# One-instruction bank evacuation, spreads by transposes, and an unsplit value product in a two-layer conditioned transformer kernel

## The chip, the cores and the metric

The kernel runs on one core of a Trainium2 chip. The metric is the device time of one execution in microseconds. The time of the kernel before is the median of three runs.

## The reference

The input x is 8 batches of 512 tokens by 512 features, with a 128-wide condition per batch. Two layers follow each other. In the first, attention with 16 heads of 32 features and then a SwiGLU with 2048 hidden features each take an RMS norm that the condition scales and shifts, and each result is scaled by a factor per batch and feature before it is added to x. The second layer is a GELU-gated layer whose hidden values are rounded to 8 bits per token and whose down weights are rounded to -1, 0, 1.

```python
x = x + a_alpha * _attention(_ada_rmsnorm(x, t, attn_gamma_w, attn_beta_w), W_q, W_k, W_v, W_o)
f_alpha = (t @ ffn_alpha_w.T)[:, None, :]
return x + f_alpha * _swiglu(_ada_rmsnorm(x, t, ffn_gamma_w, ffn_beta_w), gate_w, hidden_w, out_w, out_b)
...
def _swiglu(x, gate_w, hidden_w, out_w, out_b):
    return jax.nn.silu(x @ gate_w.T) * (x @ hidden_w.T) @ out_w.T + out_b
...
scale = cond @ norm_w.T + 1.0
h = x * (scale[:, None, :] * jax.lax.rsqrt(ms + EPS))
val, gate = jnp.split(h @ up_w.T, 2, axis=-1)
h = val * jax.nn.gelu(gate, approximate=False)
hq = h + jax.lax.stop_gradient(act_quant(h) - h)
y = hq @ wq.T
return y + x
```

## The kernel before

The work is done in 24 tiles of one batch each (features on partitions, 512 tokens along a row): eight tiles of attention (stage A), eight of SwiGLU (stage B), eight of the GELU layer (stage C). The result of A goes to memory as x1, that of B as x2. Most products are made of a high and a low part of each operand, so that one product is three matmuls per block of 128 features. Each engine has its own program, written out by hand as a list of waits and instructions; nothing else orders the work.

In stage A (`pe_A`, `act_A`, `dve_A`) a tile is 64 units, 4 groups of 16: a unit is one head and 128 queries. Slot n of TensorE's list holds the score product of unit n (L404), the four transposes of unit n - 3 (L427), and what is spread over the slots by tables: `PROJECT` says how many of the 12 matmuls of a query or key projection (L349) stand in each of 8 slots, `VALUE_PARTS` which part of the value product (L458) of the 8 units before. VectorE takes the maximum of the scores (L409) and copies every second unit's transposes out of the bank (L441); ScalarE does the exponential (L420) and copies the others (L439). The score product of unit n waits for the exponential of unit n - 3. The last 8 units' value product of a tile runs in one piece behind the loop.

The norm of the next tile is made beside each tile. GpSimd squares and adds (L236, L244), TensorE sums over features (`norm_sum`, L250), VectorE starts the reciprocal root and GpSimd refines it by small operations on a 128x4 tile `nrm` (L274 to L280). To spread the 512 token factors over all partitions GpSimd multiplies an identity by them (`rdiag`, L282) and TensorE multiplies a tile of ones by that (`norm_rows`, L287); ScalarE copies the result out of the bank (L292). In stage A the sum stands in slot 5 and the spread in slot 11 of 64, both in the bank of the odd units' transposes, and slot 12's transposes wait for ScalarE's copy. In B and C they stand before and after step 11 of 16.

In stage B a step is one block of 128 hidden features: `gate_up`, `value_up` (L715), and `out_product` (L741) of the step before. At the end of a tile VectorE evacuates four banks (`dve_B`, L841 and L844). In stage C the scale of the 8-bit rounding is spread in the same way as the norm, by two diagonals that VectorE makes (`scales`, L1002 and L1004) and two products (L904 and L907); the tile's outputs wait for the second through ScalarE's copy `fac` (L948).

```python
VALUE_PARTS = ((0, 0), (0, 0), (0, 0), (0, 2), (0, 0), (2, 4), (0, 0), (0, 0))
PROJECT = (3, 3, 3, 0, 0, 0, 0, 3)
```

## Time and profile before

| | |
|---|---|
| median of three runs | 2896.01 us (2891.96 to 2896.26) |
| profiled execution | 2898.66 us, of it span 2896.9 us |
| TensorE, VectorE, ScalarE, GpSimd busy | 97%, 58%, 48%, 19% of the span |
| attention tile | about 110 us, SwiGLU tile 132 to 136 us, GELU tile 108 to 110 us |
| DMA | 163.11 MB, mean 56 GB/s |

Busy shares are means over stages. Durations in timeline rows are of single instructions or of a run of equal ones; since matmuls are pipelined, the time that one costs is read from start to next start, as the chain of waits shows it, and not from its own duration.

### The profile page before, as it was taken

The page shows a single profiled execution, that of the slowest core. Times are in us where ns is not written, and L with a number is a line of the kernel's source. Part 1 is how long each engine was busy: PE and PEld are TensorE (multiplying, and loading weights), DVE is VectorE, ACT ScalarE, POOL GpSimd, SP SyncE. Part 2 cuts the span into 40 slices and gives each one's busy share as a digit, 9 for nine tenths or more (in the row PEclk, how much of TensorE's full clock was granted, in tenths as well). Part 3 has the DMA queues.
Part 4 walks back from the last instruction along what each step waited for, and adds up shares of the span by engine and source line. Part 5 has one row for each costly group of instructions (what it writes and reads, how often), then busy time and mean ns, then how long its engine had stood idle before and what let it go on. Part 6 is the DMA issues. An engine that isn't in the chain of part 4 may idle for free.

```text
span 2896.9 us, 42408 instructions
## 1 busy us (share of the span) xinstructions
PE 2820.3 (97%) x14776; PEld 2204.9 (76%) x14826; DVE 1672.6 (58%) x2486; ACT 1377.4 (48%) x2592; POOL 560.5 (19%) x666
## 2 busy tenths in 40 slices
PE   7999999999999999999999999999999999999997
PEld 5777777777776878787888788888777777777774
DVE  4866866866867353535343544445666566566566
ACT  4866866866866343433344343434433433334331
POOL 2211211211211030202112120303213213213100
PEclk9999999999999999999999999999999999999999
DMA  5323323323325110101010100031101011011001
GB/s 169 83 78 106 81 74 97 94 74 89 99 76 177 71 52 0 51 0 51 0 51 0 51 14 36 25 134 51 44 29 44 0 44 43 0 44 44 0 30 44
DMA packets 51756, 163.11 MB, mean 56 GB/s; under 512 B 8608, under 2 KB 8608, under 8 KB 41888
## 3 DMA queue, kind: packets, MB, share of 16 engines
q1 hardware_dynamic: 51616, 161.26, 18.1%
q8 instruction: 86, 1.41, 0.2%
q14 instruction: 54, 0.44, 0.0%
HBM read 85.73 MB, written 25.17 MB: 38 GB/s over the span
## 4 chain that ended last, share of the span: by engine, by line
PE 80%; issue 12%; DVE 4%; POOL 3%; ACT 0%; DMA 0%; POOLq 0%; DVEq 0%; ACTq 0%; SPq 0%
PE bank L715 35%; PE bank L741 12%; PE bank L427 7%; PE bank L349 6%; PE bank L404 5%; PE bank L458 4%; PE bank L364 3%; PE bank L508 3%; PE bank L875 2%; DVE xr L844 1%; POOL ss L244 1%; PE bank L287 1%; DVE ytmp L841 1%; PE bank L250 1%; POOL sq L236 1%
## 5 line engine op out<-in xcount | busy, mean ns | idle before, releaser
L715 PE MATMUL bank<-h,up 128*128 128x512 f32 x6144 | 1477.7, 397 | 25.2 <-DVE hid L964 12.1
L715 PEld LDWEIGHTS bank<-h,up 128*128 128x128 f32 x6144 | 1157.5, 189 | 292.9 <-issue 16.5
L420 ACT ACTIVATE P<-bank,negmax 128x512 f32<-128x512 f32 x512 | 352.6, 690 | 146.6 <-DVE negmax L409 142.1
L409 DVE TENSOR_REDUCE negmax<-bank 128x1 f32<-128x512 f32 x512 | 350.0, 685 | 115.9 <-PE bank L404 111.7
L732 ACT ACTIVATE act<-bank 128x512 f32<-128x512 f32 x256 | 152.3, 595 | 486.4 <-PE bank L715 356.2
L741 PE MATMUL bank<-hidden,dn 128*128 128x512 f32 x1536 | 368.1, 389 | 0.0
L771 DVE TENSOR_TENSOR prod<-bank,act 128x512 f32<-128x512 f32 x128 | 88.5, 691 | 464.4 <-PE bank L715 464.4
L741 PEld LDWEIGHTS bank<-hidden,dn 128*128 128x128 f32 x1536 | 288.5, 188 | 60.6 <-issue 0.4
L427 PE MATMUL bank<-ident,P 128*128 128x128 f32 x2048 | 308.8, 273 | 3.2 <-DVE PT L441 1.7
L274 POOL TENSOR_TENSOR nrm<-nrm 128x4 f32<-128x4 f32 x72 | 29.9, 415 | 1449.3 <-DVE nrm L264 1445.5
L427 PEld LDWEIGHTS bank<-ident,P 128*128 128x128 f32 x2048 | 253.5, 141 | 59.0 <-issue 6.0
L941 ACT ACTIVATE act<-hid 128x512 f32<-128x512 f32 x128 | 80.9, 632 | 390.1 <-DVE hid L964 390.1
L763 ACT ACTIVATE hidden<-prod 128x512 fp32r<-128x512 f32 x128 | 80.9, 632 | 311.2 <-DVE prod L771 311.2
L404 PE MATMUL bank<-QK 96*128 96x512 f32 x512 | 227.3, 445 | 0.2 <-ACT P L420 0.2
L964 DVE TENSOR_TENSOR hid<-bank,act 128x512 f32<-128x512 f32 x128 | 88.0, 688 | 231.7 <-PE bank L715 210.3
L709 DVE TENSOR_TENSOR up<-rawB,up 128x1024 fp32r<-128x1024 f32 x128 | 167.1, 1306 | 93.4 <-ACT up L705 93.4
L349 PE MATMUL bank<-h,wq 128*128 128x512 f32 x720 | 220.2, 417 | 0.0
L709 DVE TENSOR_TENSOR up<-rawC,up 128x1024 fp32r<-128x1024 f32 x128 | 167.7, 1310 | 64.6 <-ACT up L705 64.6
L441 DVE COPY PT<-bank 128x512 f32<-128x512 f32 x256 | 174.2, 680 | 5.5 <-PE bank L427 5.5
L309 POOL TENSOR_TENSOR h<-xn,h 128x512 fp32r<-128x512 f32 x92 | 119.0, 1294 | 267.9 <-ACT h L305 265.7
L296 POOL TENSOR_TENSOR xn<-xn,ss 128x512 f32<-128x512 f32 x92 | 133.1, 1476 | 176.3 <-ACT ss L292 176.3
L439 ACT ACTIVATE PT<-bank 128x512 f32<-128x512 f32 x256 | 152.5, 596 | 17.7 <-PE bank L427 17.2
(108 smaller groups left out, 2844.7 us busy)
## 6 DMA issues: line engine op xcount, KB each, us to landing
QK<-stage SPq DMA_DIRECT2D x384, 128.0 KB, 2.3
xn<-x SPq DMA_DIRECT2D x24, 1024.0 KB, 4.9
xr<-x SPq DMA_DIRECT2D x24, 1024.0 KB, 4.8
x<-xr SPq DMA_DIRECT2D x16, 1024.0 KB, 3.9
rawB<-wB SPq DMA_DIRECT2D x16, 768.0 KB, 5.5
rawC<-wC SPq DMA_DIRECT2D x16, 512.0 KB, 3.3
out<-xr SPq DMA_DIRECT2D x7, 1024.0 KB, 3.9
rawD<-wD SPq DMA_DIRECT2D x8, 512.0 KB, 5.7
```

The source lines that it names most:

```text
L296: dve.tensor_tensor(xn[:, kt], xn[:, kt], ss[:, :], ALU.mult).then_inc(s_xm, 1)
L349: mm = pe.matmul(bank[PJ_BANK[i]][:, :], wq[:, a, which, kt, 128 * FEATS[g]:128 * FEATS[g] + 128], h[:, 0, c, kt], start=(k == 0), stop=(k ...
L404: pe.matmul(bank[S_BANK[n % 3]][:, :], QK[:, g % 2, 0, hh, 128 * qt:128 * qt + 128], QK[:, g % 2, 1, hh], start=True, stop=True).then_inc( ...
L409: dve.reduce_max(negmax[:, n:n + 1], bank[S_BANK[n % 3]][:, :], AX.X, negate=True).then_inc(s_nm, 1)
L420: act_.activation(P[:, n % 4], bank[S_BANK[n % 3]][:, :], ACT.Exp, bias=negmax[:, n:n + 1], accum_out=sums[:, n // UN % 2, c:c + 1]).then_ ...
L427: mm = pe.transpose(bank[T_BANK[n % 2]][:, 128 * kt:128 * kt + 128], P[:, n % 4, 128 * kt:128 * kt + 128], ident[:, :])
L439: eng.activation(to, src, ACT.Copy).then_inc(s_evA, 1)
L441: eng.tensor_copy(to, src).then_inc(s_evV, 1)
L709: dve.tensor_tensor(up[:, p, 1], raw[:, j, 0:2 * D], up[:, p, 0], ALU.subtract).then_inc(s_ul, 1)
L715: mm = pe.matmul(bank[to][:, :], up[:, p, a, D * half + 128 * kt:D * half + 128 * kt + 128], h[:, par, c, kt], start=(k == 0), stop=(k == 11))
L732: act_.activation(act[:, p], bank[G_BANK][:, :], func).then_inc(s_act, 1)
L741: mm = pe.matmul(bank[Y_BANK[m]][:, :], dn[:, p, a, 128 * m:128 * m + 128], hidden[:, p, c], start=(first and k == 0), stop=(last and k == 2))
```

## The change

SwiGLU's output banks are evacuated by one VectorE instruction: bank times the factor per feature, plus xr. The bias is brought in earlier: the product of bias and factor, `fbias`, is made once in the head, and ScalarE adds it to xr in four instructions behind step 10 of each SwiGLU tile. TensorE's wait for free banks is moved to the new instruction.

The spreads no longer go through diagonals. `replicate` transposes, for each of four blocks of 128 tokens, the 128x1 column of factors read 128 times with stride zero, into the bank: four transposes in place of one product with ones. It serves the norm (GpSimd's `rdiag` is gone) and both token factors of stage C (VectorE's two diagonals are gone, one multiplication of a 128x4 tile by 127 is added).

In attention the value product of 8 units stands in one piece in slot 4 of 8, instead of two halves in slots 3 and 5, and the projections are spread differently.

```diff
-VALUE_PARTS = ((0, 0), (0, 0), (0, 0), (0, 2), (0, 0), (2, 4), (0, 0), (0, 0))
-PROJECT = (3, 3, 3, 0, 0, 0, 0, 3)
+VALUE_PARTS = ((0, 0), (0, 0), (0, 0), (0, 0), (0, 4), (0, 0), (0, 0), (0, 0))
+PROJECT = (2, 2, 2, 2, 0, 2, 2, 0)
...
+        def replicate(pe, at, v):
+
+            for c in range(KT):
+                mm = pe.transpose(bank[at][:, 128 * c:128 * c + 128], v[:, c:c + 1].to_broadcast([128, 128]),
+                                  ident[:, :])
+            return mm
...
-            pool.wait_ge(s_nt, 12 * T + 12)
-            pool.tensor_tensor(rdiag[:, :, :], EYE, spread(r), ALU.mult).then_inc(s_rd, 1)
...
-            pe.wait_ge(s_rd, T + 1)
-            pe.matmul(bank[at][:, :], ones[:, :], rdiag[:, :, :].rearrange("p c q -> p (c q)"),
-                      start=True, stop=True).then_inc(s_nb, 1)
+            pe.wait_ge(s_nt, 12 * T + 12)
+            replicate(pe, at, nrm[:, 2]).then_inc(s_nb, 1)
...
             if after0:
-                at_least(pe, s_y, KT * t)
+                at_least(pe, s_xo, KT * t)
...
+                if j == 10:
+                    act_.wait_ge(s_xr, 16 * (T + 1))
+                    act_.wait_ge(s_modv, 4)
+                    for m in range(KT):
+                        act_.activation(xr[:, m], xr[:, m], ACT.Identity,
+                                        bias=fbias[:, t, m:m + 1]).then_inc(s_xb, 1)
...
+            dve.wait_ge(s_xb, KT * (t + 1))
             for m in range(KT):
-                at_least(dve, s_xo, KT * t + m)
-                dve.tensor_scalar(ytmp[:, :], bank[Y_BANK[m]][:, :], bo[:, m:m + 1], mod(t, F_A, m),
-                                  ALU.add, ALU.mult).then_inc(s_y, 1)
-                dve.wait_ge(s_y, KT * t + m + 1)
-                dve.tensor_tensor(xr[:, m], xr[:, m], ytmp[:, :], ALU.add).then_inc(s_xo, 1)
+                dve.scalar_tensor_tensor(out=xr[:, m], in0=bank[Y_BANK[m]][:, :], scalar=mod(t, F_A, m),
+                                         in1=xr[:, m], op0=ALU.mult, op1=ALU.add).then_inc(s_xo, 1)
...
-                    pe.wait_ge(s_sc, 6 * (t - 1) + 5)
-                    pe.matmul(bank[C_BANK][:, :], ones[:, :], diag[0][:, :, :].rearrange("p c q -> p (c q)"),
-                              start=True, stop=True).then_inc(s_bs, 1)
-                    pe.wait_ge(s_sc, 6 * (t - 1) + 6)
-                    pe.matmul(bank[N_BANK][:, :], ones[:, :], diag[1][:, :, :].rearrange("p c q -> p (c q)"),
-                              start=True, stop=True).then_inc(s_bf, 1)
+                    pe.wait_ge(s_sc, 5 * (t - 1) + 5)
+                    replicate(pe, C_BANK, ascale[:, 1]).then_inc(s_bs, 1)
+                    replicate(pe, N_BANK, afac).then_inc(s_bf, 1)
...
-                dve.wait_ge(s_sc, n + 4)
-                dve.scalar_tensor_tensor(out=diag[0][:, :, :], in0=EYE, scalar=127.0, in1=spread(ascale[:, 0]),
-                                         op0=ALU.mult, op1=ALU.mult).then_inc(s_sc, 1)
-                dve.tensor_tensor(diag[1][:, :, :], EYE, spread(afac[:, :]), ALU.mult).then_inc(s_sc, 1)
+                dve.wait_ge(s_sc, n + 3)
+                dve.tensor_scalar(ascale[:, 1], ascale[:, 0], 127.0, None, ALU.mult).then_inc(s_sc, 1)
...
+            dve.tensor_tensor(fbias[:, :, :], mods[:, :, F_A * KT:F_A * KT + KT],
+                              bo[:, :].rearrange("p (o m) -> p o m", o=1).to_broadcast([128, B, KT]),
+                              ALU.mult).then_inc(s_modv, 1)
```

TensorE's list in stage A at slots 11 and 12 of a tile, before. L404 is the score product, L427 the transposes, L287 the spread of the norm factors, L458 the value product:

```order
L404 MATMUL bank<-QK 128x512
L58 REGISTER_ALU
L427 MATMUL bank<-ident,P 128x128 x4
L286 REGISTER_ALU
L287 MATMUL bank<-rdiag,ones 128x512
L58 REGISTER_ALU
L458 MATMUL bank<-PT_72,V 32x256
L458 MATMUL bank<-PT_73,V 32x256
```

The same place in the changed kernel, whose line numbers are lower by three (L401 score, L424 transposes, L346 projection, L455 value product; L220 is the transpose in `replicate`):

```order
L401 MATMUL bank<-QK 128x512
L58 REGISTER_ALU
L424 MATMUL bank<-ident,P 128x128 x4
L346 MATMUL bank<-h,wq 128x512 x2
L284 ISA
L220 MATMUL bank<-ident,nrm 128x128 x4
L400 REGISTER_ALU
L401 MATMUL bank<-QK 128x512
L523 REGISTER_ALU
L424 MATMUL bank<-ident,P 128x128 x4
L58 REGISTER_ALU
L455 MATMUL bank<-PT_72,V 32x256
```

The first half of the value product stood between the spread and slot 12's score product and transposes; now it comes behind them, and two projection matmuls stand ahead of the spread. L523 is where the wait for ScalarE's copy of the spread belongs, before the transposes of slot 12.

VectorE's list at the end of a SwiGLU tile, before; L709 is the split of the next weights, L841 and L844 the evacuation of one bank (three more such pairs follow, and then the next tile's first product, L771):

```order
L709 TENSOR_TENSOR up<-rawB,up 128x1024
L838 REGISTER_ALU
L58 REGISTER_ALU
L841 ISA
L841 TENSOR_SCALAR ytmp<-bank,bo,mods 128x512
L843 REGISTER_ALU
L844 TENSOR_TENSOR xr<-xr,ytmp 128x512
```

And in the changed kernel (three more of L844 follow, and then the product, L768):

```order
L706 TENSOR_TENSOR up<-rawB,up 128x1024
L841 REGISTER_ALU
L842 ISA
L844 ISA
L844 SCALAR_TENSOR_TENSOR xr<-bank,mods,xr 128x512
```

Eight 128x512 instructions ahead of the next tile's product became four.

## Rows read from the trace of the kernel before

**Rows 1.** The page, part 1: busy time and share of each engine.
```profile
PE 2820.3 (97%) x14776; PEld 2204.9 (76%) x14826; DVE 1672.6 (58%) x2486; ACT 1377.4 (48%) x2592; POOL 560.5 (19%) x666
```

**Rows 2.** TensorE's waits: waiter and releaser, us in total, times, longest.
```profile
PE bank L715 <- DVE hid L964: 12.1, 7, 1.9
...
PE bank L715 <- DVE prod L771: 10.5, 6, 1.9
PE bank L287 <- POOL rdiag L282: 7.4, 8, 3.1
...
PE bank L250 <- DVE PT L441: 2.5, 8, 0.4
```

**Rows 3.** Chain of waits, attention, slots 11 to 12: start us, us, what.
```profile
512.82 0.23 PE bank L404
...
513.50 0.86 PE bank L287 x2
514.36 1.00 PE bank L458 x16
515.36 0.43 PE bank L404
515.79 0.44 PE bank L427 x4
```

**Rows 4.** Chain of waits, attention, end of the tile before.
```profile
479.10 1.86 PE bank L458 x32
480.96 1.12 PE bank L364 x4
```

**Rows 5.** Timeline of ScalarE, slot 11: start us, us, engine, line, operation, out<-in.
```profile
514.03 0.68 ACT L420 ACTIVATE P<-bank,negmax 128x512 f32<-128x512 f32 x1
...
514.69 0.60 ACT L292 ACTIVATE ss<-bank 128x512 f32<-128x512 f32 x1
```

**Rows 6.** Timeline of TensorE, SwiGLU tile boundaries; idle time before in brackets.
```profile
1060.19 8.32 PE L715 MATMUL bank<-h,up 128*128 128x512 f32 x36
...
1204.48 4.61 PE L715 MATMUL bank<-h,up 128*128 128x512 f32 x12 [1.77 <-DVE prod L771]
...
1873.47 11.04 PE L715 MATMUL bank<-h,up 128*128 128x512 f32 x48
...
2005.89 2.88 PE L715 MATMUL bank<-h,up 128*128 128x512 f32 x12
```

**Rows 7.** Windows: length, busy of PE, PEld, DVE, ACT, POOL, granted clock, DMA.
```profile
1204.00:1209.00 5.00, 4.52 (x13) 3.57 (x14) 2.76 (x4) 1.63 (x3) 0.00 (x0) 0.66 0.59 223
```

**Rows 8.** VectorE: two timeline rows at a SwiGLU boundary, one in GELU, one group.
```profile
1197.48 1.81 DVE L844 TENSOR_TENSOR xr<-xr,ytmp 128x512 f32<-128x512 f32 x1
1199.44 0.81 DVE L841 TENSOR_SCALAR ytmp<-bank,bo,mods 128x512 f32<-128x512 f32 x1 [0.16 <-DVE xr L844]
...
2123.11 0.67 DVE L977 TENSOR_TENSOR hid<-hid,bank 128x512 f32<-128x512 f32 x1
...
L647 DVE SCALAR_TENSOR_TENSOR xr<-bank,mods,xr 128x512 f32<-128x512 f32 x32 | 24.0, 751 | 104.4 <-PE bank L508 104.4
```

**Rows 9.** GELU tile start: a row of the chain, a row of TensorE's timeline.
```profile
2226.64 0.86 PE bank L904 x2
...
2128.12 3.04 PE L715 MATMUL bank<-h,up 128*128 128x512 f32 x12 [1.85 <-DVE hid L964]
```

**Rows 10.** Timeline of TensorE, spread of the norm in a GELU tile.
```profile
2184.18 1.12 PE L287 MATMUL bank<-rdiag,ones 128*128 128x512 f32 x2 [0.29 <-POOL rdiag L282]
```

**Rows 11.** Tail: timeline of VectorE, then of TensorE.
```profile
2868.94 0.69 DVE L1002 SCALAR_TENSOR_TENSOR diag<-ident,ascale 128x512 f32<-128x512 f32 x1
...
2869.68 2.07 PE L904 MATMUL bank<-diag,ones 128*128 128x512 f32 x2 [7.28 <-DVE diag L1002]
```

**Rows 12.** Head: the chain of waits, then timeline of TensorE.
```profile
18.41 1.05 POOL rdiag L282
...
19.50 2.07 PE L287 MATMUL bank<-rdiag,ones 128*128 128x512 f32 x2 [3.12 <-POOL rdiag L282]
```

More of the change, by code:

```diff
@@ L93, in build @@
         three_halves = place("three_halves", [128, KT], F, SM + 2848)
+        fbias = place("fbias", [128, B, KT], F, SM + 2880)
         h = place("h", [128, 2, 2, KT, L], R, H)
@@ L98, in build @@
         ss = place("ss", [128, L], F, X + 42 * KB)
-        rdiag = place("rdiag", [128, KT, 128], F, X + 44 * KB)
         wq = place("wq", [128, 2, 3, KT, D], R, W)
@@ L133, in build @@
         q = place("q", [128, 4, L], BF, X + 36 * KB)
-        diag = [place(f"diag{i}", [128, KT, 128], F, X + at * KB) for i, at in enumerate((46, 40))]
         rawD = place("rawD", [128, 2, D], F, X + 56 * KB)
@@ L159, in build @@
         s_nt = sem("s_nt")
-        s_rd = sem("s_rd")
         s_hu = sem("s_hu")
@@ L201, in build @@
         s_xo = sem("s_xo")
+        s_xb = sem("s_xb")
         s_ab = sem("s_ab")
@@ L217, in build @@
         SCALE = (NH / D) ** 0.5
-        EYE = ident[:, :].rearrange("p (o q) -> p o q", o=1).to_broadcast([128, KT, 128])
-        def spread(v):
-            return v.rearrange("p (c o) -> p c o", o=1).to_broadcast([128, KT, 128])
+        def replicate(pe, at, v):
[3 more added lines that the diff above has]
+            return mm
         def mod(b, which, kt):
@@ L872, in down @@
             if first:
-                pe.wait_ge(s_y, KT * (B + t))
+                pe.wait_ge(s_xo, KT * (B + t))
             for m in range(KT):
@@ L946, in act_C @@
                 act_.wait_ge(s_bf, t)
-                act_.wait_ge(s_y, KT * (B + t - 1))
+                act_.wait_ge(s_xo, KT * (B + t - 1))
                 act_.activation(fac[:, :], bank[N_BANK][:, :], ACT.Copy).then_inc(s_fc, 1)
@@ L990, in scales @@
             def scales():
-                n = 6 * (t - 1)
+                n = 5 * (t - 1)
                 dve.wait_ge(s_mt, t)
@@ L1015, in output @@
                                       ALU.mult).then_inc(s_y, 1)
-                    dve.wait_ge(s_y, n)
+                    dve.wait_ge(s_y, n - KT * B)
                     dve.tensor_tensor(xr[:, m], xr[:, m], ytmp[:, :], ALU.add).then_inc(s_xo, 1)
```

## The prediction

> **What bounds the kernel now.** I read the page first: TensorE is busy in 97% of the span, VectorE in 58%, ScalarE in 48% [rows 1]. A kernel of this shape gets faster in two ways only: TensorE is given less to do, or one of its waits goes. So the second view is the list of TensorE's waits [rows 2]: four lines matter here, 10.5 us behind the SwiGLU product on VectorE, 12.1 us behind the second layer's product, 7.4 us behind GpSimd's diagonal, 2.5 us behind a copy of transposed probabilities. The third is the chain of waits inside an attention tile [rows 3]: score product, four transposes and projections follow each other without a gap, so in attention every microsecond of TensorE work is a microsecond of span. The SwiGLU and GELU stages are read from the timeline at the tile boundaries [rows 6, 9], since their middle is gapless.
>
> **Attention's value product in one piece.** Before, 8 units' value product is two pieces of 16 records. A piece takes 1.00 us (514.36 to 515.36), and the score product behind it takes 0.43 where one elsewhere takes 0.23: leaving the 32-column form costs 0.20 [rows 3]. Two pieces: 2 x 1.20 = 2.40. The last 8 units of a tile already run in one piece: 1.86, and the four projections behind it take 1.12 where 4 x 0.23 = 0.92, so 0.20 again, 2.06 in all [rows 4]. Saved: 0.34. Seven such pairs in each of 8 tiles are 56, **-19.0 us**. If only the second leaving were saved it would be 56 x 0.20 = 11; I see no reason for less. Spreading the projections by twos instead of threes costs nothing: 24 per group remain, and a projection lasts the same 0.23 wherever it stands.
>
> **A new wait in the same place.** The order shows what the value piece did as cover: it stood between the spread of the norm factor (slot 11) and the transposes that need that bank back. Now only one score product stands there. ScalarE copies the factor after an evacuation and an exponential: the copy starts at 514.69, 1.87 us after slot 11 began at 512.82, and takes 0.60 [rows 3, 5], so the bank is free 2.47 after the slot's start. TensorE now gets there after 0.23 + 0.44 + 2 x 0.23 + 0.44 + 0.23 = 1.80. It waits 0.67, with the transposes, the value piece and all later scores queued behind it: 8 tiles, **+5.4 us** (0 if ScalarE were that much ahead, 11 if one more exponential of 0.68 stood before the copy). Earlier in the tile the opposite: four more projections (0.92) now stand between slot 3 and the sum of squares in slot 5, more than the 0.3 a tile that TensorE waited there for the copy, **-2.5 us** [rows 2].
>
> **Spreads by transposes.** The row spread of a norm is a 128x512 float product that takes 0.86 (513.50 to 514.36); four 128x128 transposes take 0.44 [rows 3]. In attention and SwiGLU that is 16 x 0.42 = **-6.7 us**. That a stride-zero column is read no slower than P is not shown; the ends are 0.44 and the 0.86 of the product replaced, and I take 0.44, the same instruction and shape. The Trainium skill, "TensorE: Matmul & The Clock Gate", part 4, gives about 275 ns for one transpose inside a kernel; four would be 1.10 us, dearer than the product, and these 16 would come out 3.8 us slower instead of faster. The row above has four in 0.44, so it disagrees with that page here, and I go by the row.
>
> In the GELU stage TensorE arrives early: it waits 0.29 for the diagonal, and the product then takes 1.12 [rows 10]. GpSimd's diagonal takes 1.05 [rows 12] and is gone, so the wait goes and 1.12 becomes 0.44: 0.97 in six tiles. The first tile waited 7.4 - 3.1 - 6 x 0.29 = 2.6 [rows 2]; it saves 1.05 + 0.68 = 1.7. Together **-7.5 us**.
>
> The token factors: two products of 0.86 at each tile start [rows 9] become two of 0.44, 7 x 0.84 = **-5.9 us**. VectorE's two diagonals there were covered by TensorE's own 48 matmuls and are worth nothing. The wait of 1.85 that follows (six tiles) stays: ScalarE's copy of the factor hangs on the second spread, the split of the next weights on that copy, the third product on the split. The chain and TensorE both start 0.84 earlier.
>
> **SwiGLU tile boundary.** VectorE writes four outputs, each an evacuation (0.81) and an addition (1.81) [rows 8], and only then the next tile's first product, for which TensorE waits 1.77 [rows 6]. The twelve matmuls behind that wait then last 4.61, against 2.88 for twelve undisturbed [rows 6]; in that stretch the granted clock is 0.66 of full, so part of it runs at the 1.2 GHz level [rows 7]. The price of both is read from the tiles: six begin between 1060.19 and 1873.47, 813.3 us, while the last, whose own boundary shows no wait, takes 2005.89 - 1873.47 = 132.4 [rows 6]. 813.3 - 6 x 132.4 = 18.8. After the change each output is one instruction: a bank times a factor plus xr. Attention's end has the same form at 0.75 [rows 8], four are 3.0. TensorE needs the product 8.3 us (36 matmuls) after the outputs may start [rows 6]; 3.0 + 0.69 fit with room. So the wait goes, and the clock with it: **-18.8 us**.
>
> The weak point is what GpSimd does to the new form. The addition's two inputs lie in SBUF, and it took 1.81 while GpSimd was adding squares; a product of one SBUF tile with a bank took 0.67 amid the same GpSimd work [rows 8]. The new form is of the second kind. At 1.81 each, four would be 7.24, with the product 7.9 of 8.3: just enough, and a margin that a single late start uses up.
>
> The stage's last outputs are followed by the second layer's first wait, 12.1 - 6 x 1.85 = 1.0 [rows 2], which goes as well: **-1.0 us**.
>
> What pays for it: ScalarE adds the bias, four more 128x512 instructions per tile, about 0.7 each by the exponential's 0.68 [rows 5], 2.7 in all. They stand after unit 10's hidden copy and before unit 11's activation, where TensorE has an output and a gate product, 24 matmuls or 5.5 us, to do. Covered; without that cover, 8 x 2.7 = 22 us. xr's load was issued at the tile's start, ten units earlier. SP's queue issues the same transfers, the store of x2 some 5 us sooner. The modulation product in the head is one small VectorE instruction that nobody waits for.
>
> **Head and tail.** In the head GpSimd's diagonal (1.05) and a product at the low clock (2.07, to about 1.06 in the ratio 0.44 to 0.86) lie on the path [rows 12]: **-2.1 us**. In the tail VectorE's diagonal of 0.69 becomes a 128x4 instruction (taken as 0.2, between nothing and 0.69), and the product at 2.07 becomes about 1.06 [rows 11]: **-1.5 us**.
>
> **Sum.** -19.0 + 5.4 - 2.5 - 6.7 - 7.5 - 5.9 - 18.8 - 1.0 - 2.1 - 1.5 = -59.6. The profiled execution took 2898.7 (span 2896.9 and 1.8 around it): 2839.1. The three runs' median lies 2.7 below that execution, which would give 2836.4. I say 2838.
>
> **Rivals.**
> 1. *The boundary's gain isn't had.* The outputs get short, but another wait takes their place: the next weights' split, or the new form stretched past 2.0. A wait of some 1.5 us with the drop of the clock leaves all 18.8 in: 2857. For it: both engines are full just there. Against: the last tile's boundary has the old outputs and no wait. 0.09.
> 2. *Transposes of a stride-zero column are slow* (the change doesn't do what it says). If four of them last as long as the product they replace, each of 16 + 7 + 14 spreads costs 0.42 more than I took: 15.5 us, 2854. For it: no row shows such an operand. Against it stand the 0.44 of the same shape. 0.06. By the 275 ns of the Trainium skill's page on TensorE named above, an estimate would be 37 x 0.66 = 24 us, 2862.
> 3. *The value piece starves the others, and the kernel gets slower.* For 2 us TensorE gives no scores. From slot 11's score to the end of its exponential it takes 1.9 us [rows 3, 5]; if that were laid bare after each of 56 pieces it is 106 us: 2838 + 106 = 2944. It decides from 59.6 / 56 = 1.06 us a piece upwards. Against: a score has three slots until TensorE needs its exponential, the shortest three after the change are 0.67 + 1.13 + 1.13 = 2.9, longer than 1.9, and ScalarE is busy 48% over all. 0.03.
> 4. *The clock in the GELU stage.* The same 1.85 us wait is followed by a slower stretch in only some of the six tiles; the tiles' start times move, so none to all six could be hit, 1.6 us each (4.61 [rows 6] against 3.04 [rows 9]). That is 5 us either way, inside the forecast. The value piece saving 11 rather than 19 is inside too.
>
> **Numbers.** The forecast, 2838 with 2829 to 2850, has 0.82; rivals 1 and 2 together 0.15; rival 3 0.03. The range takes in rival 1: 2829 to 2858, and most of rival 2, and leaves out rival 3, rival 2's end and some 0.1 of the forecast's tails. About 0.2%, 5.8 us, is what a measurement here can tell from no change. Faster 0.96, same 0.02, slower 0.02.
>
> **What would show it.** Right: value records in one run of 32 of about 1.86 with one 0.43 score product behind; four transposes of 0.44 with nrm as source, followed by a wait of about 0.7 for ScalarE in each attention tile; SwiGLU tiles of about 132 with no wait behind the SwiGLU product and full clock; an output instruction of about 0.75 also while GpSimd works; the 1.85 wait still there. Wrong: transposes over 0.2 each, output instructions of 1.8, TensorE waiting for ScalarE's exponentials after the value pieces, or a slower ScalarE step 10.

## The result, and the profile after

The changed kernel takes 2851.73 us (median of four runs, 2848.76 to 2853.31) against 2895.11 for the kernel before measured beside it (four runs, 2891.96 to 2896.26): a ratio of 0.985, with a 95% interval of 0.983 to 0.987. It is faster by 43.4 us, inside the range of 2829 to 2858, and 13.7 above the forecast of 2838. The profiled execution took 2852.3, of it span 2850.5, 46.4 less than before where the sum said 59.6. The rest of this section goes by those two profiled executions.

The spans are cut into stages at the same instructions: the score product of unit 3 in the first tile, the first gate product of SwiGLU, that of the GELU stage, and the first transpose of the last maxima.

| stage | before | after | saved | by the sum |
|---|---|---|---|---|
| head | 62.0 | 59.4 | 2.6 | 2.1 |
| attention | 865.5 | 855.4 | 10.1 | 19.0 - 5.4 + 2.5 + 3.4 = 19.5 |
| SwiGLU | 1078.4 | 1056.1 | 22.3 | 18.8 + 3.4 = 22.2 |
| GELU | 855.9 | 845.0 | 10.9 | 1.0 + 7.5 + 5.9 = 14.4 |
| tail | 35.1 | 34.7 | 0.4 | 1.5 |

(The 6.7 of the sum for spreads in attention and SwiGLU is split here by tiles, eight and eight.) Head and SwiGLU gave what was forecast, GELU three quarters, attention half.

The page of the changed kernel, part 1:

```profile
PE 2788.3 (98%) x14906; PEld 2204.2 (77%) x14906; DVE 1631.2 (57%) x2447; ACT 1392.6 (49%) x2624; POOL 528.7 (19%) x642
```

TensorE lost 32 us of work, and 14 us of its idle time went; together that is the 46.4. VectorE and GpSimd lost 41 and 32 us of work and ScalarE gained 15 [rows 1]. TensorE's waits in the changed kernel (waiter and releaser, us in total, times, longest), the lines that answer to [rows 2]:

```profile
PE bank L712 <- DVE hid L962: 11.1, 6, 1.8
...
PE bank L424 <- ACT ss L289: 5.6, 8, 0.7
PE bank L220 <- POOL nrm L280: 3.3, 2, 2.0
PE bank L424 <- ACT PT L436: 3.0, 10, 1.1
```

The 10.5 behind the SwiGLU product are gone, the 7.4 behind GpSimd are 3.3, the 11.1 behind the second layer's product are still there. New are 5.6 behind ScalarE's copy of the spread, forecast at 5.4, and ten waits behind its copies of the probabilities where one was before (1.1 us); without that one they are 0.2 each. A regular attention tile has one of these, of 0.20, and ahead of it another of 0.06, too short for this list.

Attention, the chain of waits of the changed kernel (start us, us, what), a place that answers to [rows 3, 4]:

```profile
504.39 0.23 PE bank L401
...
506.37 0.49 ACT ss L289
506.86 0.04 issue
506.91 0.66 PE bank L424 x4
507.56 1.86 PE bank L455 x32
509.43 0.43 PE bank L401
509.86 0.44 PE bank L424 x4
...
515.72 0.49 ACT PT L436
516.22 0.04 issue
516.26 0.66 PE bank L424 x4
```

The value product is as forecast: 32 records in 1.86, one score product of 0.43 behind it. ScalarE's copy ends at 506.86, 2.47 after the slot's start, to the hundredth the time that the prediction worked out. What it did not see: the four transposes behind a wait take 0.66 instead of 0.44, and at 516.26 stands a second wait, for a copy of probabilities, with the same 0.66 behind it.

SwiGLU, TensorE's timeline in the changed kernel at one boundary and at the end of the stage, then a window over the next boundary (length; busy of PE, PEld, DVE, ACT, POOL; granted clock; DMA):

```profile
1046.94 11.04 PE L712 MATMUL bank<-h,up 128*128 128x512 f32 x48
...
1970.84 2.88 PE L712 MATMUL bank<-h,up 128*128 128x512 f32 x12
```

```profile
1170.00:1190.00 20.00, 20.00 (x90) 16.56 (x89) 10.98 (x13) 9.83 (x13) 9.91 (x8) 1.00 0.38 150
```

48 gate and value products stand in a row where [rows 6] had 36, a wait and 12 more, slow ones at 1204.48; TensorE is busy throughout and at the full 2.4 GHz, where [rows 7] had 0.66. The instructions behind it, groups of the changed kernel (count, busy us, mean ns, idle before):

```profile
L844 DVE SCALAR_TENSOR_TENSOR xr<-bank,mods,xr 128x512 f32<-128x512 f32 x32 | 21.8, 745 | 7.9 <-PE bank L738 7.5 <-issue 0.5
L820 ACT ACTIVATE xr<-xr,fbias 128x512 f32<-128x512 f32 x32 | 20.4, 708 | 0.0
```

An output costs 0.68 (21.8 / 32), also beside GpSimd's squares, in place of 0.81 and, for the addition, 0.69 to 1.84: at the boundaries with a wait about two of the four additions are the long ones that [rows 8] shows, and the mean of all 32 is 1.15.

GELU, TensorE's timeline of the changed kernel at a tile start and behind the product in two tiles, then windows over those two:

```profile
2079.84 0.60 PE L220 MATMUL bank<-ident,ascale 128*128 128x128 f32 x4
...
2089.30 4.60 PE L712 MATMUL bank<-h,up 128*128 128x512 f32 x12 [1.85 <-DVE hid L962]
...
2305.97 3.01 PE L712 MATMUL bank<-h,up 128*128 128x512 f32 x12 [1.85 <-DVE hid L962]
```

The start of the tile at 2079.84 for ScalarE and VectorE:

```profile
2081.41 1.05 ACT L702 ACTIVATE up<-rawC 128x1024 fp32r<-128x1024 f32 x1
```

```profile
2081.20 1.18 DVE L982 TENSOR_SCALAR q<-hid 128x512 bf16<-128x512 f32 x1
2082.49 1.86 DVE L706 TENSOR_TENSOR up<-rawC,up 128x1024 fp32r<-128x1024 f32 x1
```

The windows:

```profile
2089.00:2094.00 5.00, 4.70 (x14) 3.46 (x15) 3.90 (x6) 2.06 (x3) 1.83 (x2) 0.66 0.00 0
...
2305.00:2310.00 5.00, 4.03 (x17) 2.78 (x18) 4.97 (x7) 2.07 (x3) 2.50 (x2) 1.00 0.00 0
```

The wait stays 1.85 in six tiles, as forecast. Behind it the twelve matmuls take 4.5 to 4.6 in four of the six tiles and 3.0 in two; before it was two and four. That is 2 x 1.55 = 3.1 us of the 3.5 missing in this stage.

The tail, TensorE's timeline of the changed kernel and of the kernel before, and a window in the last product of each, 2.1 to 2.5 us behind its start, the changed kernel first:

```profile
2823.09 1.12 PE L220 MATMUL bank<-ident,ascale 128*128 128x128 f32 x4 [6.64 <-DVE ascale L1000]
...
2825.92 16.16 PE L876 MATMUL bank<-q,wdq 128*128 128x512 bf16 x64 [0.86 <-DVE q L982]
```

```profile
2873.47 14.96 PE L875 MATMUL bank<-q,wdq 128*128 128x512 bf16 x63
```

```profile
2828.00:2830.00 2.00, 2.00 (x6) 0.76 (x5) 2.00 (x5) 0.00 (x0) 0.00 (x0) 0.50 0.91 385
...
2876.00:2878.00 2.00, 2.00 (x11) 0.87 (x9) 2.00 (x5) 0.00 (x0) 0.00 (x0) 1.00 0.00 0
```

The spread is shorter as forecast (1.12 where [rows 11] had 2.07), and the product starts 1.6 us sooner, counted from the first transpose of the maxima (10.1 us behind it, before 11.7). But it still runs at a granted 0.50, the 1.2 GHz level, four us after the spread, where the kernel before had reached 1.00, and lasts 16.16 where it lasted 14.96.

### The profile page after: what moved, and what is told of

Same layout as the page of the kernel before. It is cut to its first block, busy times and chain, and to the rows that moved or that the text cites. A ratio compares the mean times of both kernels' runs of the same rounds, so it can differ in the third digit from the quotient of the medians.

```text
span 2850.5 us, 42579 instructions
## 1 busy us (share of the span) xinstructions
PE 2788.3 (98%) x14906; PEld 2204.2 (77%) x14906; DVE 1631.2 (57%) x2447; ACT 1392.6 (49%) x2624; POOL 528.7 (19%) x642
## 4 chain that ended last, share of the span: by engine, by line
PE 92%; DVE 3%; ACT 2%; issue 2%; POOL 0%; DMA 0%; ACTq 0%; DVEq 0%; POOLq 0%
PE bank L712 48%; PE bank L738 12%; PE bank L424 7%; PE bank L346 5%; PE bank L455 4%; PE bank L876 4%; PE bank L401 4%; PE bank L361 3%; PE bank L505 3%; ACT P L417 1%; PE bank L250 1%; PE bank L220 1%; PE bank L465 0%; PE bank L1190 0%; DVE negmax L406 0%
## 5 line engine op out<-in xcount | busy, mean ns | idle before, releaser
L712 PE MATMUL bank<-h,up 128*128 128x512 f32 x6144 | 1465.1, 395 | 13.6 <-DVE hid L962 11.1
L712 PEld LDWEIGHTS bank<-h,up 128*128 128x128 f32 x6144 | 1154.0, 189 | 267.4 <-DVE hid L962 13.9
L406 DVE TENSOR_REDUCE negmax<-bank 128x1 f32<-128x512 f32 x512 | 340.6, 681 | 83.2 <-PE bank L401 83.2
L768 DVE TENSOR_TENSOR prod<-bank,act 128x512 f32<-128x512 f32 x128 | 88.5, 691 | 472.9 <-PE bank L712 472.9
L424 PE MATMUL bank<-ident,P 128*128 128x128 f32 x2048 | 309.7, 274 | 10.8 <-ACT ss L289 5.6
L424 PEld LDWEIGHTS bank<-ident,P 128*128 128x128 f32 x2048 | 249.7, 141 | 80.9 <-issue 14.3
L274 POOL TENSOR_TENSOR nrm<-nrm 128x4 f32<-128x4 f32 x72 | 22.6, 314 | 1434.2 <-DVE nrm L264 1430.4
L346 PE MATMUL bank<-h,wq 128*128 128x512 f32 x720 | 249.8, 431 | 0.0
L401 PE MATMUL bank<-QK 96*128 96x512 f32 x512 | 216.9, 424 | 0.9 <-ACT P L417 0.9
L436 ACT ACTIVATE PT<-bank 128x512 f32<-128x512 f32 x256 | 153.4, 599 | 50.1 <-PE bank L424 45.2
```

The source lines that it names most:

```text
L346: mm = pe.matmul(bank[PJ_BANK[i]][:, :], wq[:, a, which, kt, 128 * FEATS[g]:128 * FEATS[g] + 128], h[:, 0, c, kt], start=(k == 0), stop=(k ...
L401: pe.matmul(bank[S_BANK[n % 3]][:, :], QK[:, g % 2, 0, hh, 128 * qt:128 * qt + 128], QK[:, g % 2, 1, hh], start=True, stop=True).then_inc( ...
L406: dve.reduce_max(negmax[:, n:n + 1], bank[S_BANK[n % 3]][:, :], AX.X, negate=True).then_inc(s_nm, 1)
L424: mm = pe.transpose(bank[T_BANK[n % 2]][:, 128 * kt:128 * kt + 128], P[:, n % 4, 128 * kt:128 * kt + 128], ident[:, :])
L436: eng.activation(to, src, ACT.Copy).then_inc(s_evA, 1)
L712: mm = pe.matmul(bank[to][:, :], up[:, p, a, D * half + 128 * kt:D * half + 128 * kt + 128], h[:, par, c, kt], start=(k == 0), stop=(k == 11))
```

## The experiments

Twelve more kernels were measured, each beside the kernel before. The theory after the changed kernel's result: each edit does what the sum says for it, and three things were missing from the sum, the refill behind short waits in attention (the transposes behind a wait last 0.22 longer), two more waits there, and the clock behind the GELU wait. The first three runs undo one part each; the others try to remove what is left.

**tables_old.** The changed kernel with the two old tables.

```diff
-VALUE_PARTS = ((0, 0), (0, 0), (0, 0), (0, 0), (0, 4), (0, 0), (0, 0), (0, 0))
-PROJECT = (2, 2, 2, 2, 0, 2, 2, 0)
+VALUE_PARTS = ((0, 0), (0, 0), (0, 0), (0, 2), (0, 0), (2, 4), (0, 0), (0, 0))
+PROJECT = (3, 3, 3, 0, 0, 0, 0, 3)
```

> The changed kernel with the two tables of attention put back (value product in two halves, projections by threes); the other two parts stay. Theory A (the new tables save TensorE's time as forecast, but leave ScalarE too late at three places of a tile, slots 12, 19 and 35, so that half is given back): the attention stage is longer than in the changed kernel by about 6 to 7 us, 2858 us in all, TensorE's waits for ScalarE's copies in attention are gone and the transposes behind them last 0.44 again. Theory B (the forecast's terms are right and the missing 13 us lie in other stages): longer by 16 us, 2868. Theory C (the one-piece value product is worth nothing): 2850 to 2852.

Measured: 2859.40 us (ratio 0.988, 0.986 to 0.989), so the tables are worth 7.7, not the 16.1 that the sum gives them. By stages, attention is 9.9 longer than in the changed kernel, GELU stage and tail 4.5 shorter, with slower matmuls behind two of the six waits there instead of four. Attention is then 865.2, as before the change: the spread by transposes alone gained there almost nothing. The waits for ScalarE's copies are gone from its regular tiles, the two short ones too; what is left is one in the last tile, as before the change:

```profile
PE bank L424 <- ACT PT L436: 1.1, 1, 1.1
```

The chain of waits shows where some of the shorter spread went:

```profile
511.94 0.44 PE bank L220 x4
512.38 1.00 PE bank L455 x16
513.38 0.43 PE bank L401
513.81 0.63 PE bank L424 x4
```

The spread is 0.42 shorter, so TensorE reaches the bank that much sooner and loses 0.19 at the next transposes (0.63 for 0.44).

**outputs_old.** The changed kernel with the old SwiGLU outputs and without ScalarE's additions.

```diff
-                    for m in range(KT):
-                        act_.activation(xr[:, m], xr[:, m], ACT.Identity,
-                                        bias=fbias[:, t, m:m + 1]).then_inc(s_xb, 1)
...
-                dve.scalar_tensor_tensor(out=xr[:, m], in0=bank[Y_BANK[m]][:, :], scalar=mod(t, F_A, m),
-                                         in1=xr[:, m], op0=ALU.mult, op1=ALU.add).then_inc(s_xo, 1)
+                dve.tensor_scalar(ytmp[:, :], bank[Y_BANK[m]][:, :], bo[:, m:m + 1], mod(t, F_A, m),
+                                  ALU.add, ALU.mult).then_inc(s_y, 1)
+                dve.tensor_tensor(xr[:, m], xr[:, m], ytmp[:, :], ALU.add).then_inc(s_xo, 1)
```

> The changed kernel with SwiGLU's outputs put back to two instructions per bank, and ScalarE's four bias additions taken out; tables and spreads stay. If the boundary's wait and the low clock behind it are due to these instructions: six tiles of 134 to 136 us instead of 132, 2871 us in all (19 to 20 more than the changed kernel). If the wait had only moved and the gain came from the spreads' shorter work: under 10 more, 2861 or less.

Measured: 2865.37 us (ratio 0.990, 0.988 to 0.991), 13.6 above the changed kernel. TensorE's timeline at the fifth and the sixth boundary:

```profile
1592.88 3.02 PE L712 MATMUL bank<-h,up 128*128 128x512 f32 x12 [1.76 <-DVE prod L768]
...
1727.04 4.61 PE L712 MATMUL bank<-h,up 128*128 128x512 f32 x12 [1.87 <-DVE prod L768]
```

The wait is back in all six boundaries, the slower matmuls in one; the kernel before had them in four. A tile with the wait alone lasts 1190.77 - 1056.74 = 134.03, 2.05 more than the changed kernel's 131.98, so 6 x 2.05 + 1.6 = 13.9. The 18.8 of the sum is that and three more slow stretches of 1.6; the 19 to 20 that this run was expected to cost counted them in.

**spreads_old.** The changed kernel with diagonals and products of ones in place of the transposes.

```diff
-            replicate(pe, at, nrm[:, 2]).then_inc(s_nb, 1)
+            pe.matmul(bank[at][:, :], ones[:, :], rdiag[:, :, :].rearrange("p c q -> p (c q)"),
+                      start=True, stop=True).then_inc(s_nb, 1)
...
-                    replicate(pe, C_BANK, ascale[:, 1]).then_inc(s_bs, 1)
-                    replicate(pe, N_BANK, afac).then_inc(s_bf, 1)
+                    pe.matmul(bank[C_BANK][:, :], ones[:, :], diag[0][:, :, :].rearrange("p c q -> p (c q)"),
+                              start=True, stop=True).then_inc(s_bs, 1)
+                    pe.matmul(bank[N_BANK][:, :], ones[:, :], diag[1][:, :, :].rearrange("p c q -> p (c q)"),
+                              start=True, stop=True).then_inc(s_bf, 1)
```

> The changed kernel with the diagonals and products with ones put back; tables and one-instruction outputs stay. By the forecast's terms the spreads are worth 6.7 + 7.5 + 5.9 + 3.6 = 24 us: 2875. By the two traces (3.4 in attention, 3.4 in SwiGLU, about 10 in GELU with a tail that hardly gained, 2.6 in the head): 19 to 21, 2872. In GELU the number of tiles whose 1.85 us wait is followed by twelve matmuls of 4.5 us instead of 3.0 may be another one than the changed kernel's four (two before): each is 1.5 us.

Measured: 2868.90 us (ratio 0.991, 0.989 to 0.992): the transposes are worth 17.2. By stages of the traces: head 2.1, attention 0.8, SwiGLU 3.6, GELU and tail 11.7. Only two tiles of this run have the slower matmuls behind the 1.85 us wait, four in the changed kernel; at equal clocks GELU and tail would differ by 11.7 + 2 x 1.55 = 14.8, an estimate, against 14.9 in the sum. SwiGLU's 3.6 for eight spreads is 0.45 each (forecast 0.42), so that the stride-zero column costs no more than the 0.44 of any transpose is shown. In attention the waits of this run (its lines L296, L301, L436 are the product of ones, ScalarE's copy and the transposes) say where the rest went:

```profile
PE bank L296 <- POOL rdiag L291: 7.6, 8, 3.1
...
PE bank L436 <- ACT ss L301: 3.6, 8, 0.5
```

The wait for ScalarE's copy is 0.45 here and 0.70 with transposes: more than half of a shorter spread turns into a longer wait.

**value_slot5.** The value product one slot later, the spread two slots later, so that the one covers the other again.

```diff
-ROWS_SLOT = LAG + 8
+ROWS_SLOT = LAG + 10
...
-VALUE_PARTS = ((0, 0), (0, 0), (0, 0), (0, 0), (0, 4), (0, 0), (0, 0), (0, 0))
-PROJECT = (2, 2, 2, 2, 0, 2, 2, 0)
+VALUE_PARTS = ((0, 0), (0, 0), (0, 0), (0, 0), (0, 0), (0, 4), (0, 0), (0, 0))
+PROJECT = (2, 2, 2, 2, 2, 0, 2, 0)
```

> The changed kernel with the value product in slot 5 of 8 and the norm's spread in slot 13 of the tile, so that the value product again stands between the spread and the transposes that wait for ScalarE's copy (projections 2,2,2,2,2,0,2,0). Theory A: the wait behind the spread (0.94 us and a refill of 0.2 per tile) goes, 8 x 1.1 = 9 us less, about 2843; the two later waits of a tile stay. Rival: the copy is late because ScalarE is behind as a whole; then the wait shows up a few slots later and the time stays within 3 us of 2852.

Measured: 2844.28 us (ratio 0.983, 0.982 to 0.984), 7.4 below the changed kernel, of it 5.0 in attention; the line "ACT ss" is gone from TensorE's waits. So the missing cover is shown as a cause of that wait. The two short ones stay. The 5.6 of waits with 8 x 0.22 of refill would be 7.4 in attention alone; 2.4 of it did not come, and the GELU stage, with slower matmuls behind two of its waits instead of four, makes up for that in the median.

**value_slot5_spread_mods** and **value_slot5_mods_alone.** To thin out ScalarE's work near the two other waits, its modulations (`norm_mod`, on ScalarE; the second expectation names the wrong engine) and the last high part stand later than in value_slot5; then the modulations alone.

```diff
-MOD_SLOTS = (15, 17, 19, 21)
+MOD_SLOTS = (15, 18, 21, 24)
...
-HI_SLOTS = (26, 28, 30, 32)
+HI_SLOTS = (26, 28, 30, 34)
```

> As value_slot5, and ScalarE's norm instructions spread wider (modulations in slots 15, 18, 21, 24 instead of 15, 17, 19, 21; high parts in 26, 28, 30, 34 instead of 26, 28, 30, 32). Theory A (ScalarE is late only where two units' evacuation and exponential meet these extra instructions): the waits near slots 19 and 35 (0.4 and 0.6 us a tile) go too, 8 us less than value_slot5, about 2835. Rival (VectorE's or TensorE's own order makes them): no change against value_slot5.

> The value product in slot 5 of 8 and the spread of the norm in slot 13, as in value_slot5 (2844.3), and of the two shifts tried with it (2857.5) only that of VectorE's four modulations to slots 15, 18, 21 and 24. Theory that the other shift, of the last high part to slot 34, made TensorE wait for GpSimd's low part and cost the 13 us: that wait (7.2 us in seven) is gone, 2841 to 2845. Rival, that the later modulations themselves cost it, by making GpSimd start late: the wait stays at about 1 us in seven tiles, 2855 or more.

Measured: 2857.50 (0.988, 0.986 to 0.989) with both, 2852.99 (0.985, 0.984 to 0.987) with the modulations alone, against 2844.28 without. Both miss. The waits of TensorE, first of the run with both, then of that with the modulations alone:

```profile
PE bank L346 <- POOL h L306: 7.2, 7, 1.0
...
PE bank L424 <- ACT PT L436: 4.2, 11, 0.6
```

```profile
PE bank L424 <- ACT PT L436: 6.0, 18, 1.1
```

The wait for GpSimd's low part does come from the later high part, as the theory had it; but the later modulations cost by themselves, 3.1 us more of waits for ScalarE's copies in 18 places in place of 10 (value_slot5: 2.9 in 10) and 6.1 in the attention stage; 3.4 more lie in GELU, where four waits instead of two are followed by slower matmuls. The two short waits that the changed kernel has in a regular attention tile, 0.06 and 0.20, are absent only with the old tables (tables_old); which of ScalarE's instructions they hang on stays open.

**factor_copy_late.** The prediction had the GELU wait hang on ScalarE's copy of the factor. Here the copy stands one step later.

```diff
-            if prev:
-                act_.wait_ge(s_bf, t)
-                act_.wait_ge(s_xo, KT * (B + t - 1))
-                act_.activation(fac[:, :], bank[N_BANK][:, :], ACT.Copy).then_inc(s_fc, 1)
             for j in range(2, JT):
                 step(j, j % 2, end=(j == JT - 1))
+                if prev and j == 2:
+                    act_.wait_ge(s_bf, t)
+                    act_.wait_ge(s_xo, KT * (B + t - 1))
+                    act_.activation(fac[:, :], bank[N_BANK][:, :], ACT.Copy).then_inc(s_fc, 1)
```

> The changed kernel with ScalarE's copy of the token factor (GELU stage) moved from before step 2 to behind it, so that the split of the next weights no longer stands behind the second spread. If the 1.85 us wait of six tiles hangs on spread, copy, split, product in that order: the wait goes, and with it the slower matmuls behind it: 6 x 1.85 + 4 x 1.55 = 17 us less, 2834. If VectorE's queue, stretched by GpSimd's squares, is what is late: under 5 us less.

Measured: 2850.18 us (ratio 0.985, 0.984 to 0.986), the wait 1.85 in all six as before. ScalarE's part of the split now starts at 2078.36, 3 us sooner than in the changed kernel (2081.41), and it helps nothing: VectorE's part starts 0.2 sooner, 2.45 after the spread instead of 2.65, and lasts 0.2 longer, 2.06 instead of 1.86. The timeline of VectorE in this run, and TensorE behind it:

```profile
2080.18 0.69 DVE L975 TENSOR_TENSOR hid<-hid,bank 128x512 f32<-128x512 f32 x1 [2.40 <-PE bank L220]
2080.91 1.17 DVE L982 TENSOR_SCALAR q<-hid 128x512 bf16<-128x512 f32 x1
2082.00 2.06 DVE L706 TENSOR_TENSOR up<-rawC,up 128x1024 fp32r<-128x1024 f32 x1
...
2086.60 1.76 DVE L971 TENSOR_TENSOR mx<-mx,act 128x512 f32<-128x512 f32 x1
2088.28 0.68 DVE L962 TENSOR_TENSOR hid<-bank,act 128x512 f32<-128x512 f32 x1
...
2089.01 1.21 PE L712 MATMUL bank<-h,up 128*128 128x512 f32 x4 [1.85 <-DVE hid L962]
```

VectorE idles 2.4 us for the spread and then works without a gap up to the product that TensorE waits for, with a rounding of 1.17, a split of 2.06 and a maximum of 1.76. Their prices elsewhere in the stage are 0.43, 1.22 and 0.68. What is special here is GpSimd: its squares for the next tile start on the second spread. The last GELU tile of the changed kernel, which has no next tile to square for, has a split of 1.23 in this place and no wait behind it. So the new theory: VectorE's own queue, stretched by GpSimd, is the bound. The next two runs test both halves.

**gpsimd_later.** GpSimd starts its squares on product 2 of the tile.

```diff
-                    pool.wait_ge(s_bf, 2 * i + (1 + par))
+                    pool.wait_ge(s_mul, 2 * JT * i + (JT * (B + 1 + par) + 3))
```

> The changed kernel, with GpSimd's squares of the next GELU tile started on product 2 of the tile instead of on the second spread. In the changed kernel VectorE's queue between the first part of the rounding and product 2 is some 3.2 us longer than its instructions take alone (round 1.17 for 0.43, split 2.06 for 1.22, maximum 1.76 for 0.68) while GpSimd squares, and TensorE waits 1.85 behind product 2 in six tiles, with slower matmuls behind it in four. Theory that GpSimd's squares stretch that queue: the wait goes in all six, 6 x 1.85 = 11.1, and four slow stretches of 1.5, 6.0: 2851.7 - 17 = 2835. If half of the stretch is from something else, 1.85 - 1.6 = 0.25 stays and the slower matmuls go: 2837. Rival, that VectorE's queue is too long also without GpSimd: 2847 to 2852, the wait over 1.0. Rival, that the later squares make the norm spread late for TensorE in steps 10 to 12: a wait on GpSimd in each tile, 2840 or more.

Measured: 2844.43 us (ratio 0.983, 0.982 to 0.984), 7.3 below the changed kernel. The timeline of VectorE, and of TensorE one step later:

```profile
2080.63 0.43 DVE L982 TENSOR_SCALAR q<-hid 128x512 bf16<-128x512 f32 x1
...
2081.93 1.22 DVE L706 TENSOR_TENSOR up<-rawC,up 128x1024 fp32r<-128x1024 f32 x1 [0.86 <-ACT up L702]
...
2089.35 2.28 DVE L706 TENSOR_TENSOR up<-rawC,up 128x1024 fp32r<-128x1024 f32 x1
...
2091.73 5.69 PE L712 MATMUL bank<-h,up 128*128 128x512 f32 x24 [1.33 <-issue]
```

The stretch is gone from the first instructions and with it the 1.85 and every slower stretch of matmuls behind it. VectorE's split still starts 2.65 after the spread (2079.28), held by ScalarE's (0.86 of waiting for it), as in the changed kernel; so the start of the split is not what made the 1.85. But the stretch has only moved: now the next split takes 2.28, ends at 2091.63, and TensorE waits 1.3 us in six tiles. The view names no releaser there; by its times it is this split. That is why the run gained 7 and not the 15 to 17 that the theory gave it. One tile has two more waits at its end, 0.6 and 1.4, the first behind ScalarE's split; they come back in other runs below, and what causes them was not tried.

**fac_split_early.** factor_copy_late, and VectorE's split of weights 3 ahead of its wait for the spread, in the idle 2.4 us.

```diff
+            split_up_lo(dve, s + 3, 3, 1, rawC)
             if prev:
                 dve.wait_ge(s_bs, t)
                 quantise(0, 0, block(0, 1 - par), False)
-            split_up_lo(dve, s + 3, 3, 1, rawC)
```

> The changed kernel with ScalarE's copy of the factor behind step 2 of a GELU tile and VectorE's split of weights 3 moved ahead of its wait for the first spread, into a time in which VectorE idles for 2.4 us. Moving the copy alone took ScalarE's own split 3 us forward and left the wait of 1.85 as it was. Theory that VectorE's queue behind the spread is what counts: the split (2.06 in the queue behind the spread, 1.22 alone) leaves that queue, the product comes 2.06 earlier, the wait of 1.85 goes in six tiles and the slower matmuls in four: 2851.7 - 11.1 - 6 = 2835. If the split ends after the spread, about 0.5 of it still delays the queue: a wait of some 0.3, 2837. Rival, that something other than VectorE's queue (the split of weights 2 on ScalarE, the banks) holds product 2: the wait stays over 1.5, 2850.

Measured: 2842.20 us (ratio 0.982, 0.981 to 0.983), 9.5 below. Again the 1.85 is gone and a shorter wait stands one step later, 0.87 in six tiles, behind a split of 2.30; the theory gave it 15 to 17 too. One tile has the two waits at its end, 0.7 and 1.4.

**value_slot5_gpsimd_later.** Both edits.

> value_slot5 (2844.3) with gpsimd_later's edit. The two touch different stages, so what each is worth should add: by the theory of gpsimd_later 2844.3 - 17 = 2827; by its rival, that VectorE's queue is too long also without GpSimd, 2840 to 2844.

Measured: 2841.96 us (ratio 0.981, 0.980 to 0.983). Together they give 9.8 below the changed kernel, not 7.4 + 7.3: value_slot5 had slower matmuls behind only two of its six waits, so less was left to save, and here two tiles, not one, have the two more waits at their end, 0.6 to 1.4.

**fac_split_gpsimd_product5** and **slot5_fac_split_gpsimd_product5.** The early split, GpSimd's squares behind product 5 where VectorE idles 2.8 us a step; then with value_slot5's tables.

```diff
-                    pool.wait_ge(s_bf, 2 * i + (1 + par))
+                    pool.wait_ge(s_mul, 2 * JT * i + (JT * (B + 1 + par) + 6))
```

> fac_split_early (2842.2), with GpSimd's squares started behind product 5 of the tile, where VectorE idles 2.8 us in each step of 6.4. In fac_split_early, as in gpsimd_later, the wait behind product 2 is gone and one of 0.87 stands one step later, because the squares then stretch the split of the weights after it (2.30 for 1.23). Theory that this is the same stretch, moved: the 0.87 goes in six tiles with some 0.2 of refill behind it, 2842.2 - 6 x 1.07 = 2836, and a GELU tile lasts 104.7 instead of 105.73. Rival, that the squares cost the same wherever they stand: a wait of about 0.9 shows in steps 6 to 8, 2841 to 2843. Rival, that the squares come too late for the sum in step 11 or the spread: a wait on GpSimd there, over 2843.

> fac_split_gpsimd_product5 with the tables of value_slot5. The attention stage of value_slot5 was 5.0 us shorter than that of the changed kernel (850.4 against 855.4 by the traces), and nothing of the GELU stage hangs on it: by the first theory 2836 - 5 = 2831, by the rival that the squares cost the same anywhere 2837.

Measured: 2830.53 us (ratio 0.978, 0.977 to 0.980) and 2826.99 (0.977, 0.976 to 0.978). The first theory holds, and both come out lower than it said, 2836 and 2831: in the first, fac_split_early's pair of waits at the end of a tile is gone as well, 2.6 us of the surplus. Timeline of the first, VectorE's split, GpSimd's first square, and the spreads of two neighbouring tiles:

```profile
2086.14 1.23 DVE L706 TENSOR_TENSOR up<-rawC,up 128x1024 fp32r<-128x1024 f32 x1 [0.48 <-ACT up L702]
```

```profile
2102.36 1.04 POOL L236 TENSOR_TENSOR ss<-xn 128x512 f32<-128x512 f32 x1 [39.21 <-DVE hid L962]
```

```profile
2078.53 0.60 PE L220 MATMUL bank<-ident,ascale 128*128 128x128 f32 x4
2182.95 0.60 PE L220 MATMUL bank<-ident,ascale 128*128 128x128 f32 x4
```

TensorE waits for no product, split or sum from the second tile on, and a GELU tile lasts 104.42, against 105.73 with the wait of 0.87 and 106.8 (108.3 with slower matmuls) in the changed kernel. In the second one tile has that pair again, 0.70 and 1.40, and lasts 107.03; attention is 3.9 shorter than in the first, GELU 2.6 longer. The last kernel is 24.7 us below the changed one and 2.3% below the kernel before, the fastest of the study.

## Why the prediction was right, and where it was not

**SwiGLU boundary (-18.8, with the spread -22.2): right,** 22.3 measured. The outputs are of the second kind, as argued: 0.68 each beside GpSimd (the 1.81 that it gives each old addition holds for about two of four, but its sum does not use it), and ScalarE's additions are covered. Rival 1 did not come. The term was read as one price for a wait and its clock; outputs_old splits it: 2.05 for the wait, 1.6 for the clock, and how often the second comes varies from kernel to kernel.

**Spreads (-6.7, -7.5, -5.9): the price right, the place wrong in attention.** Rival 2 did not come, and four transposes of a stride-zero column take the 0.44 of the nearest row. (The 275 ns for one in the Trainium skill, "TensorE: Matmul & The Clock Gate", part 4, taken four times would have made them slower than the products; spreads_old shows them faster. The prediction reads a disagreement with that page out of the 0.44. There is none: one transpose of L427 lasts 273 ns on average in the trace before, and four in a row together 0.60, since they overlap; the 0.44 is what they cost in the flow.) Eight of the sixteen spreads, those in attention, stand before a wait for ScalarE; there a faster spread mostly waits longer, and 3.4 became 0.8.

**Value product in one piece (-19.0): the step that failed.** The piece costs exactly what was read, 56 x 0.34. The step that failed is the sum around it, which took a tile to shorten by all of it less one wait. A regular tile should have lost 19.0 / 8 = 2.38 + 0.42 + 0.31 - 0.67 = 2.44 and lost 1.33 (average of seven, from the sums of squares of tile to tile). Of the missing 1.1 the rows show 0.95: three waits a tile with transposes of 0.66 instead of 0.44 behind them, 0.66; two waits for copies of probabilities that were not there before, 0.06 and 0.20; and the first wait, 0.70 for 0.67. The forecast counted the first wait by its idle time and did not look for the other two, which come and go with the tables.

**The new wait (+5.4): right in place and size** (5.6), too cheap by its refill. value_slot5, where the piece stays whole and this wait goes, shows that cover and not the value product's shape was at fault.

**The 1.85 in GELU: right that it stays, wrong why.** "ScalarE's copy of the factor hangs on the second spread, the split of the next weights on that copy" names a chain that exists and does set the start of VectorE's split: in the changed kernel ScalarE's split ends at 2082.46, 0.08 behind VectorE's rounding, and VectorE's starts at 2082.49. But moving the copy by a step left the wait at 1.85, and in gpsimd_later the split starts just as late and the 1.85 is gone. What makes the wait is the length of VectorE's queue, stretched by GpSimd. Since both start on the spreads, the forecast came out the same; that was luck.

**Clock in GELU and tail.** Rival 4 allowed 5 us either way; 3.1 was lost. The tail's 1.5 became 0.4: its product started 1.6 sooner, but the earlier spread did not bring the full clock sooner, and the product lasted 1.2 longer.

## What to carry to other kernels

A product that is moved takes its cover with it: list what each neighbour now waits for, and charge a short wait more than its idle time (here 0.2 to 0.5 us more). Where a queue looks longer than its instructions, compare their durations with the same instructions elsewhere in the stage; here three of VectorE's instructions took 1.7 to 2.7 times as long beside GpSimd's squares, and moving the squares, one split and one copy to other places in the tile was worth 21 us, more than the tables. And before a shorter instruction is counted, ask whether the next thing on its engine waits for another one anyway.

## What was not expected of the hardware

- GpSimd's additions and squares stretch only some of VectorE's instructions: rounding 0.43 to 1.17, maximum 0.68 to 1.76, split 1.22 to 2.30, all from SBUF; a product with a bank stays at 0.67 and the new output at 0.68. The Trainium skill, "SBUF — State Buffer", section "Who interferes with whom", says that a VectorE instruction with two SBUF inputs contends with a GpSimd instruction that reads SBUF, and one with at most one SBUF input, outside certain modes, does not. The rows agree for the maximum and the split, which have two, and for the product and the output, which have one and a bank. The rounding has one as well and is stretched; by that page it would have to run in one of these modes, which no run here shows.
- The same wait of 1.85 us is followed by a granted clock of 0.66 over the next 5 us in one tile, a part of them at the 1.2 GHz level, and of 1.00 in another of the same execution (2089 and 2305 above). After the waits of 0.87 and 1.3 in gpsimd_later and fac_split_early no such stretch was seen.
- Four transposes behind a wait of 0.06 to 0.7 us take 0.66, in the flow 0.44; a GELU wait of 1.85 costs 106.8 - 104.4 = 2.4 in the tile's length at the full clock. What the surplus consists of was not tried.
